# Combining expert results in eight pieces on three engines, with loads issued from two queues

## The edit

The combining goes in eight pieces of two tiles. Loads of 256 KB are issued alternately by SyncE (even pieces) and ScalarE (odd ones); both wait for all scatters. For each piece ScalarE multiplies the second result by its weight into `second`, GpSimd adds `x1` to it (one instruction of 256 columns), and VectorE multiplies the first result by its weight and adds that sum (two instructions). SyncE issues eight stores of 128 KB.

```diff
--- before.py
+++ after.py
@@ -45,6 +45,8 @@
 PARCELS = [(T * b, T) for b in range(B - 1)] + [(TILES - T, T // 2), (TILES - T // 2, T // 2)]
 R = 6
 U = 3
+PIECES = 8
+PT = TILES // PIECES
 
 
 _names = [("ident", P), ("upper", P), ("ones", P), ("kmask", GRP), ("klow", 1), ("qlow", 1), ("vmask", CH * CHEADS), ("ebase", E),
@@ -244,7 +246,8 @@
         dn_full, y_done = sem("dn_full"), sem("y_done")
         exp_w = sem("exp_w")
         wts_done = sem("wts_done")
-        ld_y = [sem(f"ld_y{b}") for b in range(B)]
+        ld_y = [sem(f"ld_y{i}") for i in range(PIECES)]
+        sum_done = sem("sum_done")
         second_done = sem("second_done")
         res_done = sem("res_done")
         stored = sem("stored")
@@ -311,6 +314,13 @@
 
             row = queue.value_load(tbi[0:1, 2, e:e + 1], min_val=REG * e, max_val=REG * e + TOK)
             queue.dma_start(rows_dram[ds(row, P), :], cint[:, 2 * TILES:].bitcast(f32)).then_inc(padded, 16)
+
+        def load_results(queue, i):
+
+            queue.dma_start(yt_all[:, PT * i:PT * i + PT, :], y_dram[2 * P * PT * i:2 * P * PT * (i + 1), :]
+                            .rearrange("(t p k) d -> p t (k d)", p=P, k=2)).then_inc(ld_y[i], 16)
+
+        yt_all = yy.rearrange("p b t d -> p (b t) d")
 
         @block.sync
         def _(sp):
@@ -362,13 +372,12 @@
 
             for r in range(R):
                 sp.wait_ge(y_out[r], 16 * len(range(r, NT, R)))
-            for b in range(B):
-                sp.dma_start(yy[:, b, :, :], y_dram[2 * S * b:2 * S * (b + 1), :]
-                             .rearrange("(t p k) d -> p t (k d)", p=P, k=2)).then_inc(ld_y[b], 16)
-            for b in range(B):
-                sp.wait_ge(res_done, b + 1)
-                sp.dma_start(out[b].rearrange("(t p) d -> p t d", p=P), res[:, T * b:T * b + T, :]).then_inc(stored, 16)
-            sp.wait_ge(stored, 16 * B)
+            for i in range(0, PIECES, 2):
+                load_results(sp, i)
+            for i in range(PIECES):
+                sp.wait_ge(res_done, i + 1)
+                sp.dma_start(out.rearrange("b (t p) d -> p (b t) d", p=P)[:, PT * i:PT * i + PT, :], res[:, PT * i:PT * i + PT, :]).then_inc(stored, 16)
+            sp.wait_ge(stored, 16 * PIECES)
 
         @block.tensor
         def _(pe):
@@ -692,12 +701,15 @@
                 relu(j)
 
             act.wait_ge(wts_done, 1)
-            for b in range(B):
-                act.wait_ge(ld_y[b], 16)
-                for t in range(T):
-                    n = T * b + t
-                    a = act.activation(second[:, n, :], yy[:, b, t, D:2 * D], ACT.Copy, scale=wts[:, 3, n:n + 1])
-                a.then_inc(second_done, 1)
+            for r in range(R):
+                act.wait_ge(y_out[r], 16 * len(range(r, NT, R)))
+            for i in range(1, PIECES, 2):
+                load_results(act, i)
+            for i in range(PIECES):
+                act.wait_ge(ld_y[i], 16)
+                for n in range(PT * i, PT * i + PT):
+                    last = act.activation(second[:, n, :], yt_all[:, n, D:2 * D], ACT.Copy, scale=wts[:, 3, n:n + 1])
+                last.then_inc(second_done, 1)
 
         @block.vector
         def _(dve):
@@ -966,14 +978,12 @@
                 if j >= 2:
                     result(j - 2, ex.pop(j - 2))
 
-            for b in range(B):
-                dve.wait_ge(ld_y[b], 16)
-                for t in range(T):
-                    n = T * b + t
-                    last = dve.scalar_tensor_tensor(acc[:, n, :], yy[:, b, t, 0:D], wts[:, 2, n:n + 1], x1[:, n, :], ALU.mult, ALU.add)
-                do(last)
-                dve.wait_ge(second_done, b + 1)
-                dve.tensor_tensor(res[:, T * b:T * b + T, :], acc[:, T * b:T * b + T, :], second[:, T * b:T * b + T, :], ALU.add).then_inc(res_done, 1)
+            for i in range(PIECES):
+                dve.wait_ge(ld_y[i], 16)
+                dve.wait_ge(sum_done, i + 1)
+                for n in range(PT * i, PT * i + PT):
+                    last = dve.scalar_tensor_tensor(res[:, n, :], yt_all[:, n, 0:D], wts[:, 2, n:n + 1], acc[:, n, :], ALU.mult, ALU.add)
+                last.then_inc(res_done, 1)
 
         @block.gpsimd
         def _(pool):
@@ -1105,6 +1115,10 @@
                 if j + 1 < NT:
                     ids(j + 1)
                 y_send(j)
+            for i in range(PIECES):
+                ts = slice(PT * i, PT * i + PT)
+                pool.wait_ge(second_done, i + 1)
+                pool.tensor_tensor(acc[:, ts, :], second[:, ts, :], x1[:, ts, :], ALU.add).then_inc(sum_done, 1)
 
 
 # ---- launch ----
```

## The program it belongs to

```python
weights, sel = jax.lax.top_k(xs @ Wg, 2)
weights = softmax(weights)
h = relu(einsum('td,edf->etf', xs, W1) + b1)
out_e = einsum('etf,efd->etd', h, W2) + b2
picked = out_e[sel, tok[:, None]]
out = einsum('tk,tkd->td', weights, picked)
x = x + tanh(g_ffn) * out
```

## Baseline

| | us |
|---|---|
| median of 3 runs | 252.04 (251.65 to 252.15) |
| profiled execution, its own time | 253.46 |
| span in the profile | 251.6 |
| start of the first load of results, in the span | 237.43 |
| busy in the whole span: TensorE / VectorE / ScalarE / GpSimd | 189.3 / 170.2 / 116.8 / 118.1 |

### Its profile

How to read it: one execution, slowest core, us unless ns; L and a number is a source line. 1 busy time by engine, 2 the same in 40 slices (tenths; PEclk the granted TensorE clock), 3 DMA queues, 4 the chain that set the end, 5 groups by cost and what they waited for, 6 DMA issues and landing times.

```text
span 251.6 us, 5120 instructions
## 1 busy us (share of the span) xinstructions
PE 189.3 (75%) x1487; PEld 174.8 (69%) x1487; DVE 170.2 (68%) x558; ACT 116.8 (46%) x330; POOL 118.1 (47%) x225
## 2 busy tenths in 40 slices
PE   0786899999999797978842200999999999999100
PEld 0535889988988796977821200999999999998100
DVE  3479967689889889789888763155555555554055
ACT  2233434476266435634512000576676677676043
POOL 4368105104620376417627773066566566566300
PEclk9999659999999999999985555799999999999755
DMA  6798117002700370001001141212222222210095
GB/s 191 248 351 254 40 70 178 5 1 91 163 0 4 127 176 17 28 0 46 32 11 42 54 135 46 67 56 63 71 69 66 68 62 76 67 46 35 16 337 151
DMA packets 25370, 22.37 MB, mean 89 GB/s; under 512 B 3098, under 2 KB 20720, under 8 KB 25343
## 3 DMA queue, kind: packets, MB, share of 16 engines
q1 hardware_dynamic: 21359, 17.16, 24.1%
q0 software_dynamic: 2272, 4.22, 4.9%
q10 hardware_dynamic: 1712, 0.68, 1.1%
HBM read 14.61 MB, written 7.89 MB: 89 GB/s over the span
## 4 chain that ended last, share of the span: by engine, by line
PE 24%; DVE 24%; POOL 20%; issue 19%; DMA 6%; ACT 3%; SPq 1%; POOLq 1%; DVEq 0%; ACTq 0%
POOL expert_results L1098 15%; PE o_ps L479 8%; DVE smax L852 4%; DVE dif L856 4%; POOL rows_by_expert L1047 4%; PE pt_ps L466 4%; DMA ctx_sb<-in_ctx_dram 2%; PE sc_ps L503 2%; DVE xn L733 2%; PE m_ps L410 2%; POOL dest L1089 2%; PE m_ps L403 2%; DMA kblk<-expert_results 2%; ACT prob L616 1%; PE sc_ps L453 1%
## 5 line engine op out<-in xcount | busy, mean ns | idle before, releaser
L684 ACT ACTIVATE dif<-sc_ps,w_now 128x128 f32<-128x128 f32 x156 | 44.6, 368 | 23.2 <-PE sc_ps L544 23.2
L1098 POOL DMA_INDIRECT expert_results<-yt,dest x39 | 38.7, 992 | 31.1 <-POOL dest L1089 24.5
L544 PE MATMUL sc_ps<-xgT,w_now 128*128 128x128 f32 x312 | 42.4, 280 | 0.0
L556 PE MATMUL pt_ps<-prob,dif 128*128 128x128 f32 x312 | 41.4, 276 | 0.6 <-DVE yt L959 0.6
L479 PE MATMUL o_ps<-vblk,pT 128*128 128x64 f32 (+1 forms) x320 | 39.6, 282 | 0.0
L544 PEld LDWEIGHTS sc_ps<-xgT,w_now 128*128 128x128 f32 x312 | 39.2, 197 | 0.0
L479 PEld LDWEIGHTS o_ps<-vblk,pT 128*128 128x128 f32 (+1 forms) x320 | 39.1, 201 | 0.1
L556 PEld LDWEIGHTS pt_ps<-prob,dif 128*128 128x128 f32 x312 | 38.0, 192 | 0.8 <-ACT dif L684 0.7
L1047 POOL DMA_INDIRECT rows_by_expert<-rows,slot x24 | 23.8, 991 | 30.5 <-DVE slot L843 23.1
L959 DVE TENSOR_TENSOR yt<-pt_ps,b_bc 128x128 f32<-128x128 f32 x39 | 11.4, 291 | 34.3 <-PE pt_ps L556 34.3
L628 ACT ACTIVATE pT<-pt_ps 128x512 f32<-128x512 f32 (+1 forms) x48 | 21.9, 489 | 26.9 <-PE pt_ps L466 26.0
(11 more groups left out here) (140 smaller groups left out, 262.6 us busy)
## 6 DMA issues: line engine op xcount, KB each, us to landing
q_rows<-q_parts_dram SPq DMA_DIRECT2D x12, 256.0 KB, 4.7
xg<-rows_by_expert SPq DMA_DIRECT2D x39, 64.5 KB, 1.8
w_sb<-in_L_ffn_W_dram SPq DMA_DIRECT2D x1, 2048.0 KB, 12.4
w_sb<-in_L_ffn_W_dram SPq DMA_DIRECT2D x4, 512.0 KB, 9.6
kblk<-expert_results SPq DMA_DIRECT2D x4, 512.0 KB, 5.9
q_parts_dram<-q_parts SPq DMA_DIRECT2D x3, 512.0 KB, 2.8
x_sb<-in_x_dram SPq DMA_DIRECT2D x4, 256.0 KB, 8.8
out_dram<-x_sb SPq DMA_DIRECT2D x4, 256.0 KB, 2.3
```

The lines of the kernel that those rows point to most:

```text
L544: mm = pe.matmul(up_ps[:, u, k * P:k * P + P], w1_now[:, u, k * P:k * P + P], xgT[:, u, :], start=True, stop=True, skip_group_check=True)
L556: mm = pe.matmul(y_ps, hT[:, u, k * P:k * P + P], w2_now[:, u, k * D:k * D + D], start=k == 0, stop=k == KF - 1)
L684: a = act.activation(hT[:, u, k * P:k * P + P], up_ps[:, u, k * P:k * P + P], ACT.Relu, bias=w1_now[:, u, F + k:F + k + 1])
L1098: pool.indirect_dma_start(out=y_dram, out_offset=bass.IndirectOffsetOnAxis(ap=dest[:, r:r + 1], axis=0), in_=yt[:, r, :], in_offset=None, ...
```

## Timing with the edit

The edit cost 1.1% of the run time.

The changed kernel took 253.64 us (median of 15 runs) beside 252.04 us of the kernel before (15 runs). The ratio is 1.0113, with a 95% interval of 1.0074 to 1.0153: it is slower, by about 2.8 us (1.9 to 3.8). The medians, 1.6 us apart, are of all 15; some executions of either kernel are several us longer than the rest, six before and three after, and the ratio leaves these out. The profiled execution of the changed kernel took 256.83 us (span 255.0), and it reached the first load 0.7 us later than the kernel before did. So positions at the end are counted from the issue of the first load of results: 237.43 us before, 238.09 after.

The account below looks back on a forecast made before the run. Loads were taken to set each batch's start, VectorE's backlog the last one, and a store the end. Landing cases and a smaller store summed to 0 to -0.7 us; taking -0.4 gave 251.6 us, range 250.5 to 252.6.

Parts of the forecast that it names:

- three engines in a row behind each load: Per two-tile piece: ScalarE about 0.70 us, GpSimd an estimated 0.74, VectorE about 0.63, hand-overs 0.2; 2.3 us in all.
- the end of the path: After VectorE's last addition, 2.7 us for the store were taken to reach the end of the span.
- Taking the additions from VectorE: In the combining, four additions of 0.69 us leave VectorE, and its backlog at the last batch goes with them.
- 0.63 us of VectorE for a piece: VectorE's assumed share of the time behind each load of two tiles, about 0.63 us of 2.3.
- its case for a slower kernel: Paired landings and small stores delaying the last load, or GpSimd slowed beside VectorE, cost 0.7 us: 252.6 us; slower: chance 0.22.
- The landing of the last load: End of the result loads: same volume, so the last landing was expected at 246.2 us again.
- the last piece alone: If the last piece lands by itself, the last store starts at 248.5 us, 0.4 earlier than before.
- the last two together: If the last two pieces land together, the second waits for ScalarE and is ready at 249.0 us: nothing won.
- The store: At the end of the kernel, a store of half the size may give 0.1 to 0.2 us back.
- GpSimd's duration: GpSimd's addition per piece: an estimated 0.74 us, half of the 1.27 of its 128x512 addition plus 0.1.

## Looking back

### Why the prediction was wrong

The forecast was a small gain (0.4 us), with the sum of three engines in a row behind each load, and a store behind the last VectorE instruction. The kernel became 2.8 us slower (ratio 1.0113, 1.0074 to 1.0153), since GpSimd's closing DRAIN, 5.9 us behind its last instruction, now ended last.

**The main cause is GpSimd's closing drain, and the step that failed is the end of the path.** The forecast took it for granted that the span ends one store after VectorE's last instruction (2.7 us). It didn't ask what GpSimd does after its own last instruction. Before, GpSimd was done at 236.2 us, ahead of the loads, and its DRAIN ran until 242.1 while nobody needed it. The change gave GpSimd the residual additions, so its last instruction ended at 248.9; the DRAIN again took 5.9 us behind that, until 254.8, and the kernel ended at 255.0 although SyncE was through with its stores at 252.7. That this alone is enough for a loss of this size was shown by adding a single one-column addition on GpSimd to the kernel before: placed behind ScalarE's last work it made the kernel 1.15% slower (1.0031 to 1.0198), with VectorE and the stores unmoved; placed 3.5 us sooner it cost nothing (0.9995, 0.9957 to 1.0033). And with all combining taken back from GpSimd, the eight pieces took as long as the kernel before (0.9983, 0.9954 to 1.0011), but 1.05% longer with that one late instruction (1.0032 to 1.0178).

On the length of such a DRAIN a page of the Trainium skill, "VectorE: DVE Perf Modes", section "The DRAIN you can't avoid", says that the ones of a kernel's preamble and postamble take a constant 12 ns or so on all five engines. The trace of the kernel before agrees for SyncE (7 ns at the close) and, at the opening of the kernel, for all engines but GpSimd (7 to 10 ns). It doesn't agree at the close: TensorE's DRAIN took 1157 ns, ScalarE's 1301, VectorE's 728 and GpSimd's 7077, and GpSimd's took 6.1 to 7.1 us in every kernel here; the measurement decides.

**Taking the additions from VectorE didn't relieve it.** The forecast counted 0.63 us of VectorE for a piece. In the trace the multiply-adds take 0.34 us alone and up to 0.82 beside GpSimd's additions, and GpSimd's additions themselves 0.72 to 0.86 us. VectorE ended 12.5 us after the first load's issue; the forecast had 11.1 to 11.6, and the kernel before 11.5. In its case for a slower kernel the forecast named GpSimd slowed while VectorE works; it was mostly VectorE that was slowed, seven of its 16 multiply-adds by 0.4 to 0.5 us each. With GpSimd kept to the first four pieces, the multiply-adds took up to 0.86 us there, and never over 0.35 us in the last four. In this change the delay was hidden: SyncE was through with its stores 2.1 us before GpSimd's DRAIN was over, and a kernel without the delay, but with GpSimd's last instruction as late, was as slow to within some 2 us (1.0105 beside 1.0121). Were the drain gone, the later stores would remain: they were through 0.6 us later than in the kernel before.

The Trainium skill describes the mechanism under "SBUF — State Buffer", section "Who interferes with whom": a VectorE instruction with two inputs in SBUF contends with a GpSimd instruction that reads SBUF. The ports they share are an exclusive lock, and which of the two is issued first decides who is blocked. The trace agrees: the multiply-add has two such inputs, it takes 0.34 us alone, and each of the seven long ones started behind a GpSimd addition and ended 0.15 us after it.

**The landing of the last load was forecast rightly.** It landed 8.6 us after the first issue (8.8 before): the same volume from two queues took about the same time here. Of the forecast's two cases, the last piece alone or the last two together, it was the second that came. By its own terms that case has VectorE's result ready at 249.2 us (246.2, then 0.7 for ScalarE's work on the piece ahead and 2.3), 0.3 us later than before the change, and not at 249.0. **The store was underrated, in the kernel's favour:** at half the size it was confirmed 1.8 us after its issue instead of 2.3, where 0.1 to 0.2 us had been allowed. **GpSimd's duration was right for the additions that were not held up:** 0.72 us, where 0.74 was estimated from its addition of twice the width.

Why the drain takes 5.9 us is open. It isn't so behind every GpSimd instruction: at the opening of the kernel before, GpSimd's DRAIN was over less than 0.1 us after the last of four short writes (start us, us; below it the DRAIN, ns and start):

```profile
0.34 0.10 POOL L1122 MEMSET const-uint8-127<- 128x1 uint8 x1
```

```profile
L1122 POOLq DRAIN  x1: 173/173/173, 0.3 to 0.3; - x1
```

Between this DRAIN and the closing one lie 71 indirect DMAs issued by GpSimd, the 39 scatters among them, and much of its other work. They were there in every kernel here, and no kernel without them was tried.

### What to carry to other kernels

The end of a kernel is the last of all engines' ends, each with its own closing cost: look at the DRAIN of every engine in the trace, and count it from that engine's last instruction. Here GpSimd's last instruction had to be done about 6 us before the stores were through; with all of the combining on VectorE, the busier engine, the kernel was as fast as before. Before wide elementwise work is moved from VectorE to GpSimd beside it, check whether both read SBUF with VectorE's instruction having two inputs there: here the work taken off came back as waiting.

### What the hardware showed

- GpSimd's closing DRAIN was over 5.9 us behind its last instruction in all eight traces, whether that instruction was a scatter, a 128x256 addition or one column, and whether the last scatter was just over or 12 us past. At the opening of the kernel its DRAIN was over within 0.1 us, and ScalarE's and VectorE's closing ones too.
- The trace doesn't name GpSimd as the releaser: SyncE's wait of 2.0 to 3.4 us at the end is put down to TensorE's queue, which had long been idle.
- A VectorE multiply-add of 128x128 that started behind a GpSimd addition of 128x256 took 0.72 to 0.86 us instead of 0.34 and ended about 0.15 us after the addition, seven times in the changed kernel and three times with GpSimd in the first half only.
- A store of 128 KB was confirmed in 1.8 us (median), one of 256 KB in 2.3.
